# An audio tower with weight quantisation on eight cores: a new merge table for two threads of work on TensorE, VectorE and ScalarE

### What does this kernel compute?

```python
h = tok(x)
h = h + L0_attn(layernorm(h));  h = h + L0_ffn(layernorm(h))      # L0_ffn: attention, then 8 experts of 352
h = h + L1_attn(layernorm(h));  h = h + L1_ffn(layernorm(h))
h = h + L2_attn(layernorm(h));  h = h + L2_ffn(layernorm(h))
h = h + L3_attn(layernorm(h));  h = h + L3_ffn(layernorm(h))

# L1_ffn: w_fc and w_proj (4 * 512 * 512 each), in groups of 64
base = maximum(amax(abs(w_group)), 1e-8) / 15
for s in linspace(0.4, 1.0, 16):                 # 16 candidate scales, least squared error wins
    deq = clip(round(w / (base * s)), -15, 15) * (base * s)
    err = sum((deq - w) ** 2)
# L2_ffn: w_gate_up and w_proj, bf16, in groups of 64
scale = clip(mean(abs(w_group)), 1e-8);  w_hat = clip(round(w / scale), -1, 1) * scale
```

### Which lines change?

Only the table `ORDER` is replaced; the threads, their slices and the order inside each thread are the same. Its heads and ends, of several hundred entries:

```diff
 ORDER = {
     "pe": [
-        1, 9, 6, 4, 2, 4, 3, 4, 2, 4, 5, 4, 3, 4, 4, 7, 2, 3, 6, 5, 6, 5, 2, 4, 4, 4, 7, 4, 3, 4, 4, 8, 6, 5, 5, 5,
...
-        2, 2, 2, 3, 1, 11, 3, 10, 10, 2, 3, 2, 2, 2, 2, 2, 2, 4, 4, 2, 2, 2, 2, 2, 153,
+        0, 5, 4, 7, 3, 4, 2, 4, 3, 4, 2, 4, 5, 4, 2, 5, 4, 10, 7, 5, 2, 4, 6, 4, 2, 4, 6, 17, 7, 5, 4, 30, 3, 9, 3, 4,
...
+        3, 2, 3, 8, 19, 2, 2, 3, 6, 10, 3, 7, 2, 7, 4, 2, 6, 3, 2, 2, 6, 9, 2, 2, 2, 2, 2, 4, 8, 2, 2, 2, 2, 2, 1, 2,
+        140,
     ],
     "act": [
-        0, 10, 6, 18, 5, 9, 5, 15, 8, 8, 5, 2, 3, 2, 2, 4, 3, 6, 4, 4, 6, 5, 5, 3, 3, 8, 7, 4, 6, 11, 4, 16, 5, 8, 2, 8,
...
-        6, 7, 2, 3, 3, 5, 4, 7, 6, 3, 5, 5, 8, 8, 6, 2, 2, 27, 5, 6, 3, 7, 3, 8, 1, 4, 3, 2, 73,
+        5, 11, 4, 32, 14, 14, 5, 18, 3, 5, 2, 5, 3, 27, 4, 5, 5, 9, 6, 6, 2, 2, 6, 9, 2, 3, 4, 17, 6, 10, 5, 18, 2,
...
+        4, 3, 9, 1, 6, 4, 6, 1, 1, 71,
     ],
     "dve": [
-        0, 4, 11, 15, 1, 16, 7, 11, 3, 5, 5, 8, 3, 4, 6, 4, 4, 4, 4, 4, 6, 4, 8, 36, 17, 25, 7, 27, 2, 17, 5, 18, 3, 20, 5, 41,
...
-        8, 12, 6, 1, 4, 2, 4, 2, 6, 10, 6, 32, 15, 2, 4, 12, 2, 2, 1, 10, 96,
+        1, 10, 10, 12, 7, 23, 3, 9, 5, 4, 3, 8, 6, 17, 3, 31, 4, 4, 6, 1, 1, 4, 8, 28, 16, 32, 5, 18, 5, 20, 4, 11, 3,
...
+        1, 2, 4, 10, 1, 9, 88,
     ],
 }
```

### Where does the old version spend its time?

One profiled execution on the slowest core, in us unless ns is written; L12 is line 12 of the kernel. 1 busy time (PEld: TensorE's weight loads), 2 busy tenths in 40 slices (PEclk: granted clock), 3 DMA queues, 4 the chain that ended last, 5 costly groups with the idle time before them and its releaser, 6 DMA issues.

```text
span 811.6 us, 9175 instructions; the slowest of 8 cores (799.6 to 811.6 us)
## 1 busy us (share of the span) xinstructions
PE 666.8 (82%) x3283; PEld 319.2 (39%) x3283; DVE 681.9 (84%) x925; ACT 589.1 (73%) x622; POOL 25.7 (3%) x46
## 2 busy tenths in 40 slices
PE   3997897985786679899999989667994778987788
PEld 1333442431231334353444434233453666543443
DVE  4699999999999999999979989989794998866242
ACT  3999889999889999998998998895561536310110
POOL 3500000000000000000000000000000100000000
PEclk9999999998999999999999999998997869998699
DMA  6953022360140013246446525203987954588120
GB/s 149 325 189 111 1 104 104 113 199 0 61 140 1 0 52 124 72 146 209 125 140 213 158 80 182 103 1 78 307 156 165 201 118 128 131 250 308 65 78 10
DMA packets 41469, 103.34 MB, mean 127 GB/s; under 512 B 12064, under 2 KB 25168, under 8 KB 36048
## 3 DMA queue, kind: packets, MB, share of 16 engines
q1 hardware_dynamic: 16560, 77.58, 29.1%
q10 hardware_dynamic: 20352, 19.92, 8.8%
q0 software_dynamic: 4512, 5.24, 4.5%
HBM read 96.28 MB, written 11.70 MB: 133 GB/s over the span
## 4 chain that ended last, share of the span: by engine, by line
PE 39%; DVE 35%; ACT 12%; issue 7%; DMA 5%; ACTq 0%; DVEq 0%
DVE errs L1623 14%; ACT w_err L1604 7%; PE half L1579 6%; PE half L1586 6%; PE bank L1159 6%; PE bank L1290 4%; PE bank L599 4%; ACT w_int L1541 3%; DMA L_dn_store<-w_err 2%; PE bank L1005 2%; PE half L1159 2%; DVE compact L819 2%; DMA w_nat<-in_n_L_dn 2%; PE half L1576 1%; DMA w_nat<-in_n_L_pr 1%
## 5 line engine op out<-in xcount | busy, mean ns | idle before, releaser
L1623 DVE TENSOR_REDUCE errs<-w_err 128x32 f32<-128x2048 f32 x128 | 287.4, 2279 | 22.6 <-ACT w_err L1604 22.0
L1604 ACT ACTIVATE w_err<-half 128x1024 f32<-128x1024 f32 x256 | 253.0, 1056 | 33.7 <-PE half L1586 23.2
L1541 ACT ACTIVATE w_int<-w_ratio 128x2048 uint8<-128x2048 f32 x120 | 233.8, 1949 | 3.4 <-DVE w_ratio L1499 3.4
L1579 PE MATMUL half<-w_int,w_err 128*128 128x512 fp8e4 x480 | 149.0, 393 | 50.2 <-ACT w_err L1604 49.8
L1586 PE MATMUL half<-w_int,w_err 128*128 128x512 fp8e4 x512 | 158.8, 393 | 3.2 <-DVE w_int L1550 3.2
L1579 PEld LDWEIGHTS half<-w_int,w_err 128*128 128x128 bf16 x480 | 37.0, 100 | 145.9 <-ACT w_err L1604 116.5
L1586 PEld LDWEIGHTS half<-w_int,w_err 128*128 128x128 bf16 x512 | 51.1, 100 | 74.1 <-issue 16.1
L1159 PE MATMUL bank<-slab,xT 128*80 128x352 f32 (+1 forms) x176 | 63.6, 498 | 2.4 <-ACT xT L557 1.0
L599 PE MATMUL bank<-slab,xT 128*80 128x512 f32 (+4 forms) x128 | 51.7, 535 | 4.5 <-DVE rows L663 3.7
L1005 PE MATMUL bank<-slab,oT 128*80 128x512 f32 x88 | 41.7, 596 | 2.7 <-ACT oT L929 2.7
L1290 PE MATMUL bank<-slab,hidT 128*80 128x512 f32 (+1 forms) x86 | 40.8, 593 | 0.0
(11 more groups left out here) (281 smaller groups left out, 950.7 us busy)
## 6 DMA issues: line engine op xcount, KB each, us to landing
slab<-in_moe_d SPq DMA_DIRECT2D x8, 768.0 KB, 4.4
slab<-in_moe_g SPq DMA_DIRECT2D x8, 704.0 KB, 4.1
slab<-in_moe_u SPq DMA_DIRECT2D x8, 704.0 KB, 4.3
slab<-in_L0a_wq SPq DMA_DIRECT2D x4, 1024.0 KB, 16.6
slab<-in_L0a_wo SPq DMA_DIRECT2D x4, 1024.0 KB, 6.0
slab<-in_L0f_wq SPq DMA_DIRECT2D x4, 1024.0 KB, 5.7
slab<-in_L0f_wo SPq DMA_DIRECT2D x4, 1024.0 KB, 6.0
L_pr_store<-w_nat ACTq DMA_DIRECT2D x4, 1024.0 KB, 5.9
```

Of the source, the lines that this page charges most:

```text
L1541: e.activation(c.r, c.job.v, ACT.Relu, bias=QMAX, scale=-1.0 / c.n).then_inc(q_placed.sem, 1)
L1579: e.matmul(bank, take, c.before.r[:, part].bitcast(F8), start=False, stop=True, skip_group_check=True)
L1604: e.activation(c.d[:, half * HALF:(half + 1) * HALF], halves[half][:, :], ACT.Square, bias=-c.lacks * c.n).then_inc(q_sq.sem, 1)
L1623: e.tensor_reduce(c.job.errs[:, c.k, :], by_group(c.d), AX, ALU.add).then_inc(q_read.sem, 1)
```

### How long did it take before?

| | |
|---|---|
| time, median of 3 (lowest, highest) | 815.88 us (814.15, 817.3) |
| span of the profiled execution, slowest core (core 2) | 811.6 us (cores: 799.6 to 811.6) |
| VectorE busy | 681.9 us, 84%, 925 instructions |
| TensorE matmul busy | 666.8 us, 82%, 3283 instructions |
| ScalarE busy | 589.1 us, 73%, 622 instructions |
| chain that ended last | TensorE 39%, VectorE 35%, ScalarE 12%, issue 7%, DMA 5% |

### Faster or slower?

New time over old: 1.0141, so slower.

The kernel with the new table took 827.12 us (median of 4; 823.45 to 829.49) against 815.74 us: ratio 1.0141, 95% interval 1.0118 to 1.0164. It is slower by 11.4 us, where 810 us and a gain had been forecast. All ratios leave out executions in which the cores of one die ran slow at a lower granted clock; on the chip of the last two experiments the kernel before took 820.59 us, with some cores near a granted clock of 0.91 in 10 of its 11 executions.

What follows compares the result with a forecast made beforehand. VectorE was taken to set the pace during quantisation, one dependent chain the tail. From 816 us, 4 us net from the tail and 2 us from finer interleaving came off: 810 us, between 796 and 830 us.

Steps and rivals of the forecast that it cites:

- VectorE sets the pace, and only its waits can be won.: Quantising stretches, 50 to 150 us: VectorE busy 47.73 and 48.61 of 50 us; its work cannot shrink, only waits can.
- A shorter last run of chain slices is a gain: Tail after the last weights: 13 fewer TensorE slices win about 9 us, moved VectorE work costs about 5, leaving 4 us.
- The cost term: Eight VectorE slices move from the tail into the dense part and cost their busy time there, about 5 us.
- The gain term: Tail of some 102 us holding 153 TensorE slices: 13 fewer are worth about 9 us.
- The finer interleaving of the ternary part: Ternary quantisation: finer merging of chain slices may win or lose some 2 us of VectorE's named waits.
- a load behind the store: VectorE's 9.3 us wait on a load behind the L2_dn store, named as one a new order might win.
- The waits for ScalarE's squares: VectorE's 22.0 us of waits on ScalarE's squares, named among those a new order can win.
- The strongest way to the other side: Chain slices queued before their operands stop quantisation: thirty 0.7 us stalls undo 6 us, add 15, about 831; slower: 0.28.

Runs made afterwards that it cites:

- the last two experiments: New table with VectorE's 20 chain slices put back behind ternary job 9: 839.39 us; the same plus one TensorE fold ahead of 8 matmuls: 837.58 us.

### Why was the prediction wrong?

**The main cause.** The new table costs 11.4 us (815.74 to 827.12 us, ratio 1.0141, 1.0118 to 1.0164) because VectorE, which does the same 681 us of work in both, stands idle for 13.5 us more (123.7 to 137.2 us, mean of the cores in the profiled executions; the one of the new table is the longest of four). The loss is spread over the program. With only the part up to the end of the int5 jobs new, the kernel took 2.9 us more (1.0036); with only the part behind ternary job 7 new, also 2.9 us more (1.0036); the part between them adds 3.8 to 4.6 us, by two pairs of kernels (1.0082 and 1.0092 with one of the outer parts). The three in-order lists now stand to each other so that, in places, VectorE reaches an instruction before its operand. That the loss is in all three parts is shown for the time of the slowest core. On the mean of the cores the first and the last part alone cost only 1.0 and 1.7 us, and their profiled executions have no more idle time in all (124.2 and 123.6 us) than the old table's; with the middle part new it is 4.0 and 4.5 us more. Which single reordering opens each wait is shown by rows for some waits only; no edit closed one and gained the time.

**"VectorE sets the pace, and only its waits can be won."** Right, and it is what makes the result legible: busy time 681.9 and 681.4 us, the loss all in waits. This is the Trainium skill's reading too (Perfetto Trace Analysis, Optimization Strategy): find the gaps of the engine that should be saturated and what each gap waits for.

**"A shorter last run of chain slices is a gain: 9 us from the tail against 5 us of moved work."** This is the step that failed first. The cost term was right: VectorE's work behind the last ternary subtract fell from 50.6 to 45.8 us, 4.8 us. The gain term was mis-sized. The tail became 6.3 us shorter (107.1 to 100.8 us) where 9 us had been worked out from 13 of 153 TensorE slices at the mean time of a slice. What is left of it after the moved work is 1.5 us. The sum also put no price on the waits that the moved slices open ahead of the tail, and these outweigh it: the kernel with the new order behind ternary job 7 only, which has the shorter tail, was slower, not faster (1.0036, 1.0015 to 1.0056). In it the idle time ahead of ternary job 9 was 4.8 us where it had been 1.6 us. In the kernel with the whole new table it was 6.8 us, most of it one wait:

```profile
685.38 1.23 DVE L1881 TENSOR_TENSOR w_int<-w_int 128x2048 bf16<-128x2048 bf16 x1
693.45 0.69 DVE L1015 TENSOR_TENSOR h<-bank,h 80x512 f32<-80x512 f32 x1 [6.85 <-PE bank L1008]
```

VectorE is done with a ternary step at 686.6 us and stands in front of the addition of the L2 output projection until 693.45 us, with the rest of its work on ternary job 9 behind it in its list. In the old table that work stood ahead of the addition, which did not wait there on any core. The length of this wait goes with TensorE's granted clock. In the three profiled kernels that have the new order behind ternary job 7 there are 24 cores. On 13 of them the wait was 3.0 to 4.9 us, with a granted clock of 0.84 to 0.99 from 650 to 700 us; on the other 11 it was 6.7 to 8.3 us, with 0.67 to 0.85. On the core shown here the first eight matmuls of the output projection ran at a granted clock of 0.70 and the next eight at 1.00, the 2.4 GHz level:

```profile
679.57 5.17 PE L1008 MATMUL bank<-slab,oT 128*80 128x512 f32 x8 [0.51 <-ACT oT L932]
689.75 3.66 PE L1008 MATMUL bank<-slab,oT 128*80 128x512 f32 x8 [1.31 <-ACT oT L932]
```

So the order opens the wait, and a low clock goes with twice its length.

**"The finer interleaving of the ternary part wins or loses 2 us."** The sum of 810 us counted it as 2 us won. It was mis-sized, and with the wrong sign. On the way from the last int5 sum to ternary job 7 VectorE idled 6.4 us more (18.3 to 24.7 us). Two places show it. VectorE waited 4.0 us (slowest core; 3.2 to 8.0 us on the eight) for the fold of the first ternary job, the TensorE matmuls that sum its magnitudes, which came behind 8 matmuls of the L1 feed-forward; with the old table it waited 0.4 us. And VectorE waited longer for one store of quantised weights, 8.7 instead of 6.0 us on the mean of the cores. The second is not shown to be an effect of the table: in the partly new kernels the waits for such stores came to 3.4 and 7.1 us with the middle part new and to 4.3 and 6.3 us with it old, and they differ by more than that between the cores of one execution. This wait had been read as one for a load behind the store. It is one for the store itself: the step writes the buffer that is being stored.

**The int5 part was not in the sum at all.** The new table ends the first attention at 180.4 us instead of 130.5 us, and the chain makes that up by the second attention (324.6 for 331.3 us). The part as a whole still costs 2.9 us. VectorE's idle time in its first half rose by 4.5 us (27.7 to 32.2 us), while ScalarE was busy for 49.29 and 49.28 of the two 50 us stretches from 50 to 150 us (46.60 and 45.31 with the old table). The sum took its terms from the tail and the ternary part alone and so held nothing for the 550 us ahead of them. The waits for ScalarE's squares, named as something to win, grew from 22.0 to 27.2 us on the slowest cores.

**"The strongest way to the other side: slices ahead of their operands, about thirty stalls of 0.7 us, 831 us."** This is the way that it went, with fewer and longer stalls: 6.9 us at one addition and 4.0 us at one fold on the slowest core. It was given a chance of 0.28. The time lies in the range of 796 to 830 us only because the range is wide; the direction was wrong.

**What the lists do to each other.** The obvious repair was tried: the 20 chain slices of VectorE that stood early were put behind ternary job 9 again, with TensorE's and ScalarE's lists left new. It did not help: 839.39 us against 820.59 us for the old table on that chip (1.0202, 1.0138 to 1.0265). Its executions, 832.52 us and up, lie above all of the new table's, at most 829.49 us, on another chip. VectorE then waited 11.5 us for a fold that TensorE's list had behind the output projection, TensorE 8.6 us for VectorE's norm, and VectorE 9.0 us for what came of it. The Trainium skill (Advanced Engine Details and Errata, Sequencer Loop) has an engine's instructions put into a queue, where each waits for its semaphores; these waits agree with it, in that nothing overtook the waiting instruction. TensorE began that fold at 675.3 us with the old table and at 695.1 us with the new one, so the wait at the addition had covered one for the fold. This one shift on one engine was worse than either table whole. Moving one fold ahead of 8 matmuls on TensorE on top of that changed nothing (1.0209, 1.016 to 1.0259): VectorE's wait for it fell from 5.3 to 3.2 us on the mean of the cores, and that for the up product behind it rose from 3.1 to 5.0 us.

**Left open.** TensorE had a lower granted clock from 650 to 700 us, 0.69 instead of 0.80 on the slowest cores and 0.78 instead of 0.87 on the mean of the cores, and its 3283 matmuls took 5.6 us longer in all (666.8 to 672.4 us, slowest cores). With the new order behind ternary job 7 alone the mean was 0.92 in the profiled execution, so that order does not by itself lower it. Whether the rest of the new table does, or only this execution, stays open.

### What carries over to other kernels?

When two threads are merged into the in-order lists of several engines, price a new merge by the waits it opens on the engine that sets the pace, all along the program, not by how much work is left behind the last instruction of the other thread: moving a slice forward gains only the idle time that it leaves. Compare the lists at the same instruction of the slower thread, and cut the change at points where the tables stand level; the parts can then be timed on their own, and here they nearly added up. Before one engine's list is repaired alone, look at where the other lists put the operand: here the wait only moved.

### What did the hardware show?

One store of quantised weights kept VectorE waiting for 0.0 to 10.1 us on the eight cores of one execution of before, and for 0.9 to 13.2 us in after. With the stores of other jobs added it is 2.6 to 10.1 us and 4.8 to 13.2 us. The chain of waits has it from issue to the waiting instruction for 19.08 us in before and 23.23 us in after, on the slowest cores:

```profile
602.09 19.08 DMA L_dn_store<-w_err
```

```profile
608.13 23.23 DMA L_dn_store<-w_err
```

It moves 512 KB in pieces of 256 bytes (128 bf16 values), while the DMA engines are busy for 85 to 86% of the stretch from 600 to 650 us. In after, from 600 to 635 us, the queue of these stores (q10) and that of the slabs (q1) moved the same bytes, at this share of the 16 DMA engines' time:

```profile
q10 hardware_dynamic: 8219, 2.09, 29.4%
q1 hardware_dynamic: 432, 2.10, 25.0%
```

The Trainium skill (DMA: Bandwidth & Descriptors, Specifications) has line rate only from 512 bytes up. The trace agrees in direction: the small pieces took 1.2 times the engine time of the slabs for a byte (in before, from 595 to 625 us, 25.6% for 1.57 MB against 24.0% for 2.10 MB, 1.4 times). The size of the pieces does not explain the long landing: four such stores, all of 512 KB, landed after 8.5 to 23.2 us.

TensorE's clock is seen in single rows: eight matmuls of one shape took 5.17 us at a granted clock of 0.70 and 3.66 us at 1.00, 10 us apart on one core.
